# Order of the second-block scores on TensorE, and one wait more on GpSimd

### What is the reference?

```python
h = _layernorm(x, p['n1g'], p['n1b'])              # first norm (ln1)
xw = _window_partition(h)                          # shifted in the second block
q, k, v = xw @ p['qkv_w'].T + p['qkv_b']
attn = q * SCALE @ k + rel_pos_bias (+ amask in the second block)
attn = softmax(attn)
o = (attn @ v) @ p['proj_w'].T + p['proj_b']
x = shortcut + _window_reverse(o)
y = _layernorm(x, p['n2g'], p['n2b'])              # second norm (ln2)
return x + gelu(y @ p['w1'].T + p['b1']) @ p['w2'].T + p['b2']
```

### Which lines change?

In the second block (k = 1) the scores of pair 2 of a group are issued at the end of the step before, ahead of `pe_xt2`, rather than at the start of its own step. GpSimd's residual copy waits, in the second block, until the second norm's rows of the group two before are written.

```diff
         def pool_residual(pool, group):
             x_present(pool, group)
+            if k == 1:
+                after(pool, norms["ln2"]["chain"].sem, (group.g - 1) * LN_N)
             after(pool, x1_ready, group.g - 1)
             settle(pool)
             nc.gpsimd.tensor_copy(xr[:, group.odd, :, :], xa[:, group.odd, :, :]).then_inc(xr_ready, 1)
...
                 def step(do):
-                    do(pe_scores, 0, 2)
+                    if k == 0:
+                        do(pe_scores, 0, 2)
                     do(pe_up, -2)
...
                     do(pe_pv, 0, 3)
+                    if k == 1:
+                        do(pe_scores, 1, 2)
                     do(pe_xt2, -1)
                     do(pe_xt, 2)
```

### Where does the old version spend its time?

One profiled execution on the slowest core, in us unless ns is written; L12 is line 12 of the kernel. 1 busy time (PEld: TensorE's weight loads), 2 busy tenths in 40 slices (PEclk: granted clock), 3 DMA queues, 4 the chain that ended last, 5 costly groups with the idle time before them and its releaser, 6 DMA issues. The chain is left out here.

```text
span 10249.4 us, 237126 instructions
## 1 busy us (share of the span) xinstructions
PE 8511.0 (83%) x80590; PEld 5737.5 (56%) x80590; DVE 5785.9 (56%) x16784; ACT 3560.9 (35%) x6946; POOL 4074.8 (40%) x6724
## 2 busy tenths in 40 slices
PE   7999999996889888888739978997997999365774
PEld 5666666664555555555526655665665666244442
DVE  7888888885666666666533333333333333355554
ACT  4555555553555555555401111111111111111332
POOL 4665556653555555555400101001001001377675
PEclk9999999997999999999869999998998999555886
DMA  0000000000000000000030000000000000111213
GB/s 7 13 12 11 13 13 11 11 13 14 12 14 15 15 16 16 16 15 17 11 124 2 2 3 2 2 2 3 2 2 3 2 2 2 30 42 37 101 52 132
DMA packets 335996, 207.76 MB, mean 20 GB/s; under 512 B 269670, under 2 KB 309802, under 8 KB 335530
## 3 DMA queue, kind: packets, MB, share of 16 engines
q1 hardware_dynamic: 295274, 114.14, 4.5%
q10 hardware_dynamic: 11328, 56.64, 1.4%
q0 software_dynamic: 28928, 30.08, 0.9%
HBM read 101.12 MB, written 125.31 MB: 22 GB/s over the span
## 5 line engine op out<-in xcount | busy, mean ns | idle before, releaser
L647 POOL TENSOR_SCALAR k_rows<-kt,head_mask 64x196 f32<-64x196 f32 x3840 | 1691.6, 458 | 1288.4 <-ACT kt L525 1234.6
L572 DVE TENSOR_REDUCE row_max<-bank 128x8 f32<-128x392 f32 x1024 | 576.0, 563 | 972.5 <-PE bank L451 960.8
L535 ACT COPY probs_t<-bank 128x512 f32<-128x512 f32 x1024 | 599.8, 586 | 1406.0 <-PE bank L462 1381.8
L451 PE MATMUL bank<-k_rows,q_rows 128*64 128x392 f32 x3840 | 1004.2, 547 | 4.9 <-POOL k_rows L647 4.5
L475 PE MATMUL bank<-v_blk,probs_t 128*64 128x18 f32 x16384 | 923.7, 214 | 1.7 <-DVE oa L598 1.7
L475 PEld LDWEIGHTS bank<-v_blk,probs_t 128*64 128x64 f32 x16384 | 821.6, 137 | 168.8 <-issue 160.2
L1521 POOL TENSOR_SCALAR f_d_ends<-f_dps,f_cnow 128x64 f32<-128x64 f32 x56 | 23.9, 442 | 1952.8 <-DVE f_dps L1435 1952.8
L371 POOL TENSOR_TENSOR ln_rstd<-ln_var,neghalf 128x4 f32<-128x4 f32 x512 | 519.3, 1014 | 574.8 <-DVE ln_var L348 574.8
L462 PE MATMUL bank<-ident,probs 128*128 128x128 f32 x4096 | 635.5, 278 | 63.2 <-ACT probs L529 62.8
L575 DVE TENSOR_TENSOR probs<-bank,row_max 128x392 f32<-128x392 f32 x1024 | 581.9, 568 | 106.5 <-DVE row_max L572 0.5
L420 PE MATMUL bank<-ident,ln_xn 128*64 128x128 f32 x2048 | 318.7, 293 | 361.3 <-DVE ln_xn L357 302.6
(11 more groups left out here) (377 smaller groups left out, 16958.7 us busy)
## 6 DMA issues: line engine op xcount, KB each, us to landing
seats<-zero ACTq DMA_DIRECT2D x32, 528.0 KB, 5.5
e_rows<-seats SPq DMA_DIRECT2D x128, 132.0 KB
first<-xo SPq DMA_DIRECT2D x256, 49.0 KB
xa<-shifted_in SPq DMA_DIRECT2D x256, 49.0 KB
second<-xo SPq DMA_DIRECT2D x256, 49.0 KB
answers<-zero ACTq DMA_DIRECT2D x14, 896.0 KB, 12.3
r_xg<-x_tokens SPq DMA_DIRECT2D x49, 256.0 KB
x_all<-x_tokens ACTq DMA_DIRECT2D x14, 896.0 KB
```

Of the source, the lines that this page charges most:

```text
L451: i = nc.tensor.matmul(ps_s[p % 2][HALF * half:HALF * half + HALF, 0:KEYS], q_rows[:, u, w, :], rows_of(group)[:, u, w, :, :].rearrange("p ...
L535: nc.scalar.copy(probs_t[:, p % 2, :, :].rearrange("p a b -> p (a b)"), ps_pt[p % 2][:, :]).then_inc(pt_ready, 1)
L572: nc.vector.tensor_reduce(row_max[:, p % 2, :], s, AX.X, ALU.max).then_inc(max_ready, 1)
L647: i = nc.gpsimd.tensor_scalar(rows_of(group)[0:C, u, windows, h, :], src_k, head_mask[:, h:h + 1], 1.0, ALU.mult, ALU.mult)
```

### How long did it take before?

| what | before |
|---|---|
| time, median of 3 | 10258.31 us |
| profiled execution: time, span | 10251.14 us, 10249.4 us |
| mean granted TensorE clock over the span | 0.912 of full |
| TensorE (PE) busy | 8511.0 us, 83% |
| VectorE (DVE) busy | 5785.9 us, 56% |
| ScalarE (ACT) busy | 3560.9 us, 35% |
| GpSimd (POOL) busy | 4074.8 us, 40% |

### Did it help?

The edit saved 3.0% of the run time.

The kernel after took 9950.15 us (median of 4 runs, 9943.04 to 9950.45) against 10257.21 us (median of 4, 10252.93 to 10258.72): a ratio of 0.970, 95% interval 0.9683 to 0.9716, or 307 us less.

The account below looks back on a forecast made before the run. The prediction took the second block to be bound by TensorE's in-order list plus one 1.90 us wait. Its terms, 0.8 + 1.1 + 0.2 = 2.1 us a step over about 125 steps, gave 263 us: 9995 us, range 9940 to 10115.

Parts of the forecast that it names:

- a shorter VectorE operation: Second block, second norm: with GpSimd's copy and x1b held back, L357 shortens and the transposes come about 0.8 us earlier.
- the new order on TensorE: Second block: scores run inside the wait, so the MLP's first product follows the transposes' start sooner, 1.1 us a step.
- the clock: Second block after the wait: up to 1.4 us of matmul time returns, but ScalarE sets the pace; counted 0.2 us.
- the later x1b: Second block: x1b ends about 0.7 us later, delaying the MLP's output; first product 1.6 to 1.7 us after transposes' start.
- the keys come in time: Second block: keys for the moved scores are written by 3608.32, before TensorE falls idle at about 3608.87.
- The danger named as the strongest one: Second block: waits for last keys and later x1b outgrow L357's saving by 0.3 us a step: 10296 us; slower, chance 0.04.
- the other fear: Second block: remaining idle bits of about 0.4 us still cost the clock; a step gains about 1.2 us, near 10110.

### Why was the prediction right in size and partly wrong in its reasons?

The prediction was 9995 us, from 2.1 us a step; measured were 9950.15 us, near the lower end of the range given (9940 to 10115), and 2.51 us a step. The direction and the place were right. That the size was right too is in part luck. The prediction gave 0.8 us a step to a shorter VectorE operation, 1.1 to the new order on TensorE and 0.2 to the clock; with one thing changed after the other the runs showed 0.75, 0.44 and 1.32. The order was put too high by 0.7 us and the clock too low by 1.1, and the two errors mostly cancel.

**The main cause is TensorE's clock.** Of the 307 us, about 164 came from it. Before, TensorE idled 1.90 us in each step of the second block, waiting for the second norm's rows, and in 41 of 50 steps the granted clock fell, after TensorE had gone on, to the lower of its two levels, 1.2 GHz, for part of the next 8 us: four score matmuls took 1.58 us instead of 0.88. Both edits shorten the idle, together to 0.24 us, and the clock stays at 2.4 GHz, 1.00 in the profile. The proof is the kernel before with only 12 useless transposes put into the idle, which took 10088.39 us, 164 us less than before, with no piece of real work started earlier relative to the wait. The Trainium skill, "TensorE: Matmul & The Clock Gate", section "HAM oscillation — how this bites in real kernels", describes a loop in which a wait that comes in every pass makes TensorE start each pass at the lower clock. Its example waits about 3 to 5 us for a DMA. The traces here agree that a recurring wait can cost the clock, but a shorter one was enough, 1.90 us, and it did so in 41 of 50 passes and not in all.

**Wrong: the clock was counted at 0.2 us a step.** The prediction saw that up to 1.4 us of matmul time would come back, and then argued that ScalarE's table load, gelu and copies would set the pace. The clock was worth 1.32 us a step. In a step of the kernel before whose clock had fallen, ScalarE's first gelu, with its table already loaded, waited 1.03 us for TensorE's slow product, so it was TensorE that paced ScalarE there. And a step of the kernel before that had run at full clock showed the price without any experiment: 6.52 us from the transposes to the value projection against 8.10 us, with the same order and the same wait. The prediction read a single step, one with the clock down, and did not look whether the others were like it.

**Wrong in the cause: 1.1 us for moving the scores out of the way.** The prediction set 2.8 us from the transposes to the MLP's first product against 1.6 to 1.7 with the scores gone from between them. The 2.8 us is the distance in that one step with the clock down. On average the distance shrank by 1.13 us (2.47 to 1.34), but 0.70 us of that was matmuls at the lower clock; at full clock the distance had been 1.77 already. The order itself gave 0.43 us of it (1.77 to 1.34), and as a time: with the idle filled and the old order the kernel took 10088.39 us, with the scores moved and the clock equally full 10040.18 us, 48 us less. The scores' own 0.88 us do not come back in full, because TensorE then waits 0.31 us for ScalarE's copy of the transposes.

**Wrong: the later x1b was said to delay the MLP's product.** The prediction put that product 1.6 to 1.7 us behind the transposes for it; it came at 1.34. The MLP's output belongs to the group before the one whose `x1b` is being made, so it uses the `x1b` of the step before: it ran at 3607.35 us and `x1b` at 3607.95. What the product waited for was ScalarE's copy of the transposes, 0.31 us. This error made the forecast too cautious by about 0.3 us a step, in a term that was otherwise too high.

**Right: 0.8 us from L357.** This is VectorE's multiplication that writes the second norm's rows, for which TensorE waits. It went from 1.22 to 0.43 us once GpSimd's copy and `x1b` stood behind it, and with the wait on GpSimd added to the moved scores the kernel went from 10040.18 to 9950.15 us, 90 us or 0.75 us a step. The Trainium skill, "GPSIMD Engine Reference", section "Key points", says that GpSimd shares its memory interfaces with VectorE and contends with VectorE's instructions that have two inputs in that memory. L357 has two such inputs, and the trace agrees in part: 1.22 us beside GpSimd's copy and `x1b`, 0.43 with GpSimd idle. But the same operation for the first norm ran in the middle of GpSimd's key operations in each of 50 steps, and took 0.41 us; one such place in the kernel before reads

```profile
3604.51 3.81 POOL L647 TENSOR_SCALAR k_rows<-kt,head_mask 64x196 f32<-64x196 f32 x8
...
3607.61 0.41 DVE L357 TENSOR_TENSOR ln_xn<-ln_xc,ln_rstd 128x256 f32<-128x256 f32 x1
```

So it matters what GpSimd does beside it. Why the keys leave this operation alone stays open, and which of the copy and `x1b` did how much wasn't tried: the wait moved both.

**Right: the keys come in time.** The prediction said that the keys would be written before the moved scores need them. In the kernel after the keys were done at 3605.92 us (3602.11 + 3.81) and the first of the moved score matmuls started at 3606.26, with 0.34 us to spare, directly behind the value products. The danger named as the strongest one, two new waits that outgrow the gain, did not show either: between 3200 and 4200 us TensorE is idle before no score matmul. Nor did the other fear hold, that small remaining gaps would still cost the clock: with gaps of 0.24 and 0.31 us left it stayed at 1.00.

**The two edits do not simply add.** The scores alone saved 213 us and the wait alone 195 us; both saved 307, not 408. The scores alone had brought back all of the lost clock, 1.32 us a step, and the wait alone over half of it, 0.74 us (of 1.33 us a step lost before, 0.59 was left). What both had brought back counts once in the sum, and that is the difference of about 100 us.

### What carries over to other kernels?

Where TensorE idles in each pass of a loop, price the idle and the clock separately: find one pass of the same trace that ran at full clock and compare the stretch behind the wait, 6.52 against 8.10 us here. If the clock is in doubt, fill the idle with useless matmuls; what that saves is the most that an edit which closes the gap can get from the clock, and two edits that close the same gap get it only once. And before a semaphore wait is put on the path, see which group it is for: in a software pipeline the same name can stand for last step's data.

### What did the runs show of the hardware?

The same idle did not always cost the clock. In the kernel before, 9 of 50 steps ran at 1.00 behind a wait of 1.9 us. With GpSimd's wait alone, 1.07 us of idle a step, 51 of 81 steps kept the full clock; with the scores alone, 1.03 us of idle a step, every step between 2900 and 4400 us did. The hundredths by which the two differ are an unlikely reason: within the kernel with GpSimd's wait alone, steps with the same 1.04 to 1.10 us of idle fell on either side. The two kernels also differ in where TensorE's work lies around the idle (scores ahead of it, or behind the transposes); that this decides it was not tested and stays open.

Transposes of float32 were enough to hold the clock: with 12 of them in the gap (1.53 us) it stayed at 1.00 between 2800 and 4400 us, with 0.43 us of idle left.

A single VectorE operation of 128 x 256 elements was stretched from 0.41 to 1.22 us by GpSimd operations that take 0.39 and 0.72 us; beside GpSimd's key operations (64 x 196 elements, 0.46 us each) it still took 0.41.
